# Running the backward blocks of a graph layer smallest first and finishing one block in each backward pass

**Profiler page.** One profiled execution on the slowest core, in us unless ns is written; L12 is line 12 of the kernel. 1 busy time (PEld: TensorE's weight loads), 2 busy tenths in 40 slices (PEclk: granted clock), 3 DMA queues, 4 the chain that ended last, 5 costly groups with the idle time before them and its releaser, 6 DMA issues.

```text
span 5369.2 us, 69789 instructions
## 1 busy us (share of the span) xinstructions
PE 4608.2 (86%) x11928; PEld 2301.5 (43%) x11928; DVE 2955.3 (55%) x7614; ACT 2123.6 (40%) x4933; POOL 3190.6 (59%) x3338
## 2 busy tenths in 40 slices
PE   8999978877777777778876889889898899998899
PEld 4444444444444444444443333333333333333666
DVE  8999746666666666677435333333333333333552
ACT  3444444444444444444444333333333333332721
POOL 0000047777777777777776777777777777776000
PEclk9999989999999999998997555655555555555999
DMA  6333344444444444445545333333333333334000
GB/s 204 150 148 148 153 166 156 149 149 149 150 158 153 156 156 156 155 155 162 183 151 130 105 105 105 105 105 105 105 105 105 105 105 105 105 105 90 0 28 20
DMA packets 222829, 677.30 MB, mean 126 GB/s; under 512 B 59525, under 2 KB 90819, under 8 KB 197626
## 3 DMA queue, kind: packets, MB, share of 16 engines
q0 software_dynamic: 159264, 435.11, 28.8%
q1 hardware_dynamic: 63450, 241.12, 11.5%
HBM read 461.19 MB, written 214.80 MB: 126 GB/s over the span
## 4 chain that ended last, share of the span: by engine, by line
PE 35%; POOL 28%; DMA 17%; issue 12%; DVE 4%; POOLq 2%; DVEq 1%; ACT 1%; SPq 0%; ACTq 0%
PE bank L1182 17%; POOL g_mem L384 16%; DMA g_mem<-table_f,rows_i 12%; PE bank L1241 10%; POOL stage L384 10%; PE bank L1331 3%; PE bank L1318 3%; DMA g_mem<-table_b,rows_i 3%; DVE acc_mem L941 2%; POOL w_mem L384 1%; DMA stage<-table_b,rows_i 1%; DVE h_mem L754 1%; POOLq L376 1%; PE bank L1174 1%; ACT oh_mem L440 1%
## 5 line engine op out<-in xcount | busy, mean ns | idle before, releaser
L941 DVE TENSOR_TENSOR acc_mem<-bank,acc_mem 128x257 f32 x3318 | 1410.3, 425 | 2044.9 <-PE bank L1241 1780.8
L1241 PE MATMUL bank<-g_mem,oh_mem 128*128 128x257 f32 x4984 | 1878.5, 487 | 590.4 <-DMA g_mem<-table_f,rows_i 325.7
L384 POOL DMA_INDIRECT g_mem<-table_f,rows_i x1659 | 1616.0, 974 | 1139.1 <-issue 894.1
L1241 PEld LDWEIGHTS bank<-g_mem,oh_mem 128*128 128x128 f32 x4984 | 962.4, 225 | 1611.4 <-DVE acc_mem L941 931.5
L440 ACT ACTIVATE oh_mem<-iota_f,loc_f 128x128 f32<-128x128 f32 x3332 | 993.9, 387 | 1602.0 <-DVE loc_f L915 1602.0
L1182 PE MATMUL bank<-w_mem,xts 128*128 128x512 f32 x3136 | 1455.5, 604 | 13.6 <-ACT stage L457 7.2
L457 ACT ACTIVATE stage<-bank 128x512 f32<-128x512 f32 x784 | 461.2, 594 | 1294.4 <-PE bank L1182 1282.0
L384 POOL DMA_INDIRECT g_mem<-table_b,rows_i x833 | 789.4, 948 | 260.7 <-issue 198.9
L1241 PE MATMUL bank<-stage,oh_mem 128*128 128x257 f32 x1460 | 841.0, 679 | 66.1 <-DMA stage<-table_b,rows_i 19.8
L1182 PEld LDWEIGHTS bank<-w_mem,xts 128*128 128x128 f32 x3136 | 599.9, 194 | 582.1 <-issue 544.4
L384 POOL DMA_INDIRECT stage<-table_b,rows_i x730 | 692.0, 948 | 222.4 <-issue 215.1
(11 more groups left out here) (183 smaller groups left out, 1565.5 us busy)
## 6 DMA issues: line engine op xcount, KB each, us to landing
table_f<-stage SPq DMA_DIRECT2D x98, 1024.0 KB, 3.8
table_b<-stage SPq DMA_DIRECT2D x98, 1024.0 KB, 4.5
g_mem<-table_f,rows_i POOLq DMA_INDIRECT x1659, 2.8
g_mem<-table_b,rows_i POOLq DMA_INDIRECT x833, 2.7
stage<-table_b,rows_i POOLq DMA_INDIRECT x730, 2.8
out<-h_mem SPq DMA_DIRECT2D x48, 128.0 KB, 1.7
w_mem<-in_wf SPq DMA_DIRECT2D x4, 1024.0 KB, 12.5
w_mem<-in_wb SPq DMA_DIRECT2D x2, 2048.0 KB, 13.4
```

Of the source, the lines that this page charges most:

```text
L384: g.indirect_dma_start(rows[:, s, 0:D], None, table, bass.IndirectOffsetOnAxis(rows_i[:, half, t:t + 1], 0)).then_inc(done, 16)
L941: v.tensor_tensor(to, ring[t % 4][:, 0:D + 1], to, ALU.add).then_inc(S["added"], count)
L1241: te.matmul(ring[t % 4][:, 0:D + 1], onehot[:, half, s, :], rows[:, at, :], start=True, stop=True).then_inc(S["mm_done"], count)
```

**Timings so far.**

| what | value |
|---|---|
| median of 3 runs | 5373.19 us (5371.35 to 5375.61) |
| profiled execution, its own time | 5370.96 us |
| its span in the profile | 5369.2 us |
| mean granted TensorE clock | 0.812 of full speed |
| busy: TensorE / GpSimd / VectorE / ScalarE | 4608.2 / 3190.6 / 2955.3 / 2123.6 us |
| the chain that ended last, by engine | PE 35%, POOL 28%, DMA 17%, issue 12%, DVE 4% |

**Computes.**

```python
# x (6250, 256); src, dst, etypes (206250,); Wf, Wb (16, 256, 256)
def _typed_pass(feat, W, bias, src_idx, dst_idx, etypes, norm_per_edge, n):
    proj = jnp.einsum('ni,rio->rno', feat, W)
    m = proj[etypes, src_idx] + bias
    m = m * norm_per_edge[:, None]
    return segment_sum(m, dst_idx, num_segments=n)
...
    norm_f = _inv_degree(dst, n)[dst]
    m_forward = _typed_pass(feat, Wf, forward_bias, src, dst, etypes, norm_f, n)
    norm_b = _inv_degree(src, n)[src]
    m_backward = _typed_pass(feat, Wb, backward_bias, dst, src, etypes, norm_b, n)
    s = feat @ loop_weight
    s = s + s + self_bias
    return s + m_forward + m_backward
...
    weights = (jnp.einsum('bsd,do->bso', x, wr) + br)[..., 0]
    k = max(1, int(CAPACITY * s))
    kk = k - 1 if k > 1 else 1
    _, idx = jax.lax.top_k(weights, k)
    sel_idx = idx[:, :kk]
    sel = jnp.take_along_axis(x, sel_idx[:, :, None], axis=1)
    h = jax.nn.gelu(jnp.einsum('bkd,dh->bkh', sel, w1) + b1)
    y = jnp.einsum('bkh,hd->bkd', h, w2) + b2
    ...
    return processed + x
...
x = x + _L0_gnn_ref(_layernorm(x), ...)
x = x + _L0_ffn_ref(_layernorm(x)[None], ...)[0]
```

**Modification.** The tile counts of the blocks are ranked, with a few small matmuls and compares ahead of the forward passes. The second sort takes its first 20 stages before the forward passes and so ends after 38 of them in place of 42. In the next two passes VectorE copies the sorted keys of each block to the place of its rank, one copy with register offsets for each tile of a pass. With the smallest blocks first, the blocks of rank 0 to k are finished after k+1 backward passes. From the second backward pass on, VectorE folds, normalizes and adds up one finished block in small steps after tiles 1 to 12, TensorE turns it after tile 16, routes it after tile 18, multiplies it by the first matrix after tiles 19 to 22 and by the second after tiles 25 and 26, and ScalarE does the GELU; the product is kept in the block's row of the sums. After the last pass come the last block, the threshold rounds and the combination of all blocks. The load of dst is issued after all of wf.

```diff
-    ROW_PASSES = 14
+    ROW_EARLY = 20
+    ROW_PASSES = 10
     MERGE_PASSES = 4
-    SPLIT = ROW_PASSES + 7 * MERGE_PASSES
+    SORTED = ROW_PASSES + 7 * MERGE_PASSES
+    SPLIT = SORTED + 2
+    MOST = (E + NB * PADS) // P
+    WINDOW = [MOST // (NB - k) for k in range(NB - 1)]
+    LAST_WINDOW = (MOST + 1) // 2
...
+    NORM_AT = 11
+    TURN_LATE, ROUTE_AT, HIDDEN_AT, OUT_AT = 16, 18, 19, 25
...
-                if r == 0:
-                    sp.dma_start(ends_i[0][0:EP, :], dst.rearrange("(p c) -> p c", c=EC)).then_inc(S["dst_in"], 16)
+            sp.dma_start(ends_i[0][0:EP, :], dst.rearrange("(p c) -> p c", c=EC)).then_inc(S["dst_in"], 16)
...
+            def finish_rank(k):
+
+                act.wait_ge(S["late_turned"], k + 1)
+                a_.activation(xts[:, 0, :, :].rearrange("p c n -> p (c n)"), ps_t[:, 0:KC * P], ACT.Copy).then_inc(S["late_xt"], 1)
+                for m in range(HC):
+                    act.wait_ge(S["hid_done"], HC * k + m + 1)
+                    a_.activation(hid[:, m, :], pj[m % 2][:, 0:P], ACT.Gelu_apprx_tanh,
+                                  bias=b1_sb[:, m:m + 1]).then_inc(S["hid_ready"], 1)
+
+            for half in range(2):
+                one_hots(PASSES + 1, half)
+            with act.Fori(PASSES + 1, 2 * PASSES - 1) as i:
+                finish_rank(i - PASSES - 1)
                 for half in range(2):
                     one_hots(i + 1, half)
...
+            for k in (NB - 2, NB - 1):
+                finish_rank(k)
...
+            for n in range(2 * ROW_EARLY):
+                row_half(n, skeys[:, 1, :])
...
+            def copy_window(n):
+
+                size = WINDOW[n] if n < NB - 1 else LAST_WINDOW
+                from_, to = places(4 * min(n, NB), 2)
+                link(v.tensor_copy(loose_i[:, bass.ds(to, size)], loose_i[:, bass.ds(from_ + NATURAL, size)]))
...
+            def windows(first):
+
+                def between(t):
+                    n = first + t
+                    if n <= NB:
+                        copy_window(n)
+                    elif n == NB + 1:
+                        end_windows()
+                    elif n < NB + 6:
+                        at = (n - NB - 2) * (KEYS // 4)
+                        v.tensor_copy(keys[:, PASSES * TILES + at:PASSES * TILES + at + KEYS // 4],
+                                      loose_i[:, at:at + KEYS // 4]).then_inc(S["windows"], 1)
+
+                return between
+
+            for a in range(2):
+                add_tiles(SORTED + a, windows(TILES * a), RING + a)
+            dve.wait_ge(S["windows"], 4)
...
+            def finish_rank(k, blk, n):
+
+                hb = h[:, bass.ds(blk, 1), :].rearrange("p a d -> p (a d)")
+                sums = acc[:, bass.ds(blk, 1), :].rearrange("p a c -> p (a c)")
+                var1 = mv1[:, 1:2]
+                if n == 1:
+                    step(v.tensor_scalar(inv1, sums[:, D:D + 1], 1.0, None, ALU.max),
+                         v.tensor_scalar(has1, sums[:, D:D + 1], 1.0, None, ALU.min))
+                elif n == 2:
+                    step(v.reciprocal(inv1, inv1))
+                    step(v.tensor_tensor(inv1, inv1, has1, ALU.mult))
+                elif n == 3:
+                    step(v.scalar_tensor_tensor(out=hb, in0=sums[:, 0:D], scalar=inv1, in1=hb, op0=ALU.mult, op1=ALU.add))
+                elif n == 4:
+                    step(v.scalar_tensor_tensor(out=hb, in0=bias_bc[:, 0, :], scalar=has[:, 0, bass.ds(blk, 1)], in1=hb,
+                                                op0=ALU.mult, op1=ALU.add))
+                elif n == 5:
+                    step(v.scalar_tensor_tensor(out=hb, in0=bias_bc[:, 1, :], scalar=has1, in1=hb, op0=ALU.mult, op1=ALU.add))
+                elif n == 6:
+                    step(v.bn_stats(stats1, hb))
+                    step(v.bn_aggr(mv1, stats1))
+                elif n == 7:
+                    step(v.tensor_scalar(neg1, mv1[:, 0:1], -1.0, None, ALU.mult),
+                         v.tensor_scalar(var1, var1, 1.0, EPS, ALU.mult, ALU.add))
+                    step(v.tensor_scalar(tmp1.bitcast(I32), var1.bitcast(I32), 1, None, ALU.logical_shift_right))
+                    step(v.tensor_scalar(rstd1.bitcast(I32), tmp1.bitcast(I32), -1.0, float(0x5F3759DF), ALU.mult, ALU.add))
+                elif n < NORM_AT:
+                    step(v.tensor_tensor(tmp1, rstd1, rstd1, ALU.mult))
+                    step(v.tensor_tensor(tmp1, tmp1, var1, ALU.mult))
+                    step(v.tensor_scalar(tmp1, tmp1, -0.5, 1.5, ALU.mult, ALU.add))
+                    step(v.tensor_tensor(rstd1, rstd1, tmp1, ALU.mult))
+                elif n == NORM_AT:
+                    if not isinstance(k, int) or k > 0:
+                        dve.wait_ge(S["late_turned"], k)
+                    v.tensor_scalar(xh[:, 1, :], hb, neg1, rstd1, ALU.add, ALU.mult).then_inc(S["late_xh"], 1)
+                elif n == NORM_AT + 1:
+                    dve.wait_ge(S["late_xh"], k + 1)
+                    step(v.tensor_tensor(hb, hb, xh[:, 1, :], ALU.add))
+                    end_steps()
+
+            def keep_rank(k, blk):
+
+                dve.wait_ge(S["wt_done"], k + 1)
+                v.tensor_scalar(wts[:, bass.ds(blk, 1)], ps_s[:, bass.ds(k, 1)], br_sb[:, 0:1], 0.0, ALU.add, ALU.add).then_inc(S["y_kept"], 1)
+                dve.wait_ge(S["y_done"], k + 1)
+                v.tensor_tensor(acc[:, bass.ds(blk, 1), 0:D].rearrange("p a d -> p (a d)"), ps_y, bias_bc[:, 3, :],
+                                ALU.add).then_inc(S["y_kept"], 1)
+
+            def next_ranks(i):
+
+                v.tensor_copy(blk_i[0:1, 0, HALF:HALF + 2], order_b[0:1, bass.ds(i + 1 - PASSES, 2)]).then_inc(S["rank_next"], 1)
+
+            def add_backward(i, tiles, finishing=True, keeping=True):
+
+                for half in range(2):
+                    blocks = load_blocks(i, half, 2 if finishing and half == 0 else 0)
+                    if half == 0 and finishing:
+                        kept, ended = blocks[HALF:HALF + 2]
+                    for s in range(min(HALF, tiles - half * HALF)):
+                        t = half * HALF + s
+                        add_tile(i, t, blocks[s], TILES - t if t == tiles - 1 else 1)
+                        if finishing and t in (0, 1, 3):
+                            dve.wait_ge(S["added"], TILES * i + t + 5)
+                        if finishing and t == 0 and keeping:
+                            keep_rank(i - PASSES - 2, kept)
+                            dve.wait_ge(S["y_kept"], 2 * (i - PASSES))
+                        if finishing and t > 0:
+                            finish_rank(i - PASSES - 1, ended, t)
...
-            dve.wait_ge(S["h_ready"], 3 * NB + 1)
-            fold_scales(1)
-            with dve.Fori(0, NB // CHUNK) as c:
-                rows = fold_sums(c)
-                step(*[fold_bias(1, c * CHUNK + b) for b in range(CHUNK)])
-                step(*[v.bn_stats(stats2[:, b, :], rows[b]) for b in range(CHUNK)])
-                step(*[v.bn_aggr(mv[:, b, :], stats2[:, b, :]) for b in range(CHUNK)])
-                step(v.tensor_copy(lt[:, 0:CHUNK], mv[:, 0:CHUNK, 1]))
-                finish_statistics(mv[:, 0:CHUNK, 0], lt[:, 0:CHUNK], mneg[:, bass.ds(c * CHUNK, CHUNK)],
...
+            keep_rank(NB - 2, kept)
+            for n in range(1, NORM_AT + 2):
+                finish_rank(NB - 1, ended, n)
...
+            dve.wait_ge(S["y_done"], NB)
+            link(v.tensor_tensor(acc[:, bass.ds(ended, 1), 0:D].rearrange("p a d -> p (a d)"), ps_y, bias_bc[:, 3, :], ALU.add))
+            with dve.Fori(0, NB // CHUNK) as c:
+                for b in range(CHUNK):
+                    hb = h[:, bass.ds(c * CHUNK + b, 1), :].rearrange("p a d -> p (a d)")
+                    v.scalar_tensor_tensor(out=hb, in0=acc[:, bass.ds(c * CHUNK + b, 1), 0:D].rearrange("p a d -> p (a d)"),
+                                           scalar=wsel[:, bass.ds(c * CHUNK + b, 1)], in1=hb,
...
+            pe.wait_ge(S["rank_ready"], 1)
+            te.matmul(ps_rank[0:NB, 0:2 * NB], lt[0:NB, :], has[0:NB, :, :].rearrange("p a b -> p (a b)"),
+                      start=True, stop=True).then_inc(S["rank_done"], 1)
...
+            def turn_late(k):
+
+                pe.wait_ge(S["y_kept"], 2 * k + 2)
+                pe.wait_ge(S["late_xh"], k + 1)
+                for c in range(KC):
+                    last = te.transpose(ps_t[:, c * P:(c + 1) * P], xh[:, 1, c * P:(c + 1) * P], ident[:, :])
+                last.then_inc(S["late_turned"], 1)
+
+            def router(k):
+
+                pe.wait_ge(S["late_xt"], k + 1)
+                for c in range(KC):
+                    last = te.matmul(ps_s[:, bass.ds(k, 1)], xts[:, 0, c, :], wr_sb[:, c:c + 1], start=c == 0, stop=c == KC - 1)
                 last.then_inc(S["wt_done"], 1)
 
+            def hidden(k, m):
+
+                pe.wait_ge(S["hid_ready"], HC * k + max(m, 1))
```

(200 more changed lines are left out.)

114 lines of the change are left out of this document (41 added, 73 removed).

**Effect.** The kernel now needs 5.8% less time.

The changed kernel takes 5061.28 us (median of 4 runs, 5058.33 to 5062.97) against 5373.55 us of the kernel before (4 runs), a ratio of 0.9418 with a 95% interval of 0.9402 to 0.9435: 312.3 us less. The profiled execution took 5059.74 us, with a span of 5058.0 us.

What follows compares the result with a forecast made beforehand. The prediction took GpSimd's gathers to pace the backward passes at 42.4 us each. From 5373 us it took 320 for the moved ending and added 25 for preparation and 50 for pass losses: 5128 us, range 5045 to 5260 us.

Steps and rivals of the forecast that it cites:

- what is removed: After the last backward tile: of some 409 us of ending, about 90 us stay, which removes about 320 us.
- the gathers pace the backward passes: Backward passes: GpSimd issues one gather each 1.25 us, so a pass of 34 tiles lasts 42.4 us.
- the clock would rise and make room: Backward passes: TensorE's granted clock rises from 0.56 at a load of 0.74, so the gathers keep the pace.
- The dear case: Backward passes: clock stays at 0.56, TensorE paces at 56 us a pass, about 5730 us; chance of slower 0.08.
- the added costs: Before and in the passes: 25 us for ranks, early sort stages and window copies, 50 us lost over the passes.
- ranks, early sort stages and window copies: New work on ordering the blocks: an estimated 25 us added.
- about 1 us lost in each pass: Backward passes: bursts and VectorE's steps cost about 1 us a pass, 50 us in all.
- The ending: After the last pass: one block, the rounds, 49 combining steps, handoffs and the last store stay, about 90 us.
- The threshold rounds: After the last pass: the rounds stay and take at most 36 us.
- combining the blocks: End of the kernel: 49 combining steps at 0.41 us, 20 us.
- The one block that is finished after the last pass: After the last pass: about 10 us with its folding and 10 us in TensorE.
- handoffs and the last store: End of the kernel: counted within the about 90 us that stay, with no size of their own given.

**Why the prediction was right, and which of its terms were not.**

**The main cause: an ending of 411 us became one of 92 us, and the passes that took its work did not get longer.** From the last addition of the backward passes to the end, the kernel spent 411.4 us before and spends 92.0 us after. All else together grew by 8.3 us. With the new order of the blocks alone, and the old ending, the kernel took 5374.49 us against 5372.17 us, the same within the spread of the runs: the order makes an early finish possible and is worth nothing by itself. The prediction had put what is removed at about 320 us; it was 319.4 us.

**That the gathers pace the backward passes was right.** The prediction read one gather every 1.25 us from GpSimd's rows. After the change it is 800 gathers in 1000 us, the same. With the feed-forward products left out of the passes the kernel took 5059.92 us, with them 5061.28 us; with the gathers of every second backward tile left out it took 4811.83 us (one run), and gathers that followed a pause of 10 us, with nothing under way, still started 1.25 us apart. The Trainium skill, "DMA: Bandwidth & Descriptors", section "SWDGE vs HWDGE vs iDMA", says that a DMA issued from GpSimd has its descriptors computed there in software. This trace agrees in that each gather keeps GpSimd busy for 0.95 us, with all gathers and with every second one left out.

**That the clock would rise and make room came true, but not as the step had it.** The prediction compared a load of 0.74 over a whole new pass with a load of 0.78 in the forward passes, where the granted clock was 0.97, and expected the clock to rise likewise. It rose to 0.75 on average (3000 to 4000 us), and the average hides two levels: the products came in one half of a pass, and it rose there. Four stretches of the kernel after, each about half a pass, the first without products and the next with them (length; busy PE, PEld, DVE, ACT, POOL; clock, DMA share, GB/s):

```profile
4113.00:4133.00 20.00, 17.56 (x33) 7.32 (x33) 12.21 (x47) 8.37 (x19) 15.13 (x17) 0.57 0.37 105
4133.00:4156.00 23.00, 18.43 (x92) 13.70 (x91) 9.61 (x33) 11.59 (x28) 17.36 (x19) 0.98 0.36 106
4156.00:4176.00 20.00, 18.87 (x33) 8.20 (x33) 12.04 (x46) 8.37 (x19) 15.11 (x16) 0.50 0.36 105
4176.00:4198.00 22.00, 18.71 (x92) 14.21 (x90) 8.97 (x30) 11.59 (x28) 16.68 (x18) 0.93 0.37 104
```

The half with the products runs near 2.4 GHz, the other near 1.2 GHz. That is enough: at the low level the sums take 710.8 us for 646 tiles, 1.10 us each, still under the 1.25 us of a gather; at the high level 0.64 us, so 17 tiles and the 8.2 us of products take about 19 us of the 21 us that 17 gathers take. At the low level the same half would need some 35 us (an estimate: 17 x 1.10 us and twice 8.2 us). The Trainium skill, "TensorE: Matmul & The Clock Gate", part 1 on the HAM clock gate, says that the low level is the default and activity lifts it. The trace agrees: from 3000 to 4600 us the mean clock was 0.62 without the products in the passes and 0.76 with them. The dear case that the prediction named, a clock that stays at 0.56 so that TensorE becomes the pace at about 5730 us, did not come.

**The terms that failed are the added costs.** The prediction added 25 us for ranks, early sort stages and window copies, and 50 us for about 1 us lost in each pass. Measured are 8.2 us in place of these 75 us: 3.3 us until the backward passes start (2861.9 to 2865.2 us), 2.8 us over all 49 of them up to the last gather, or 0.06 us a pass, and 2.1 us behind the last gather. The error was to price work by its busy time, or by a guess, without asking which engine had to wait for it. The early sort stages fill idle time of VectorE ahead of the forward passes, as these stretches before and after show (length; busy PE, PEld, DVE, ACT, POOL; clock, DMA share, GB/s):

```profile
560.00:720.00 160.00, 160.00 (x402) 72.67 (x401) 86.15 (x83) 67.14 (x124) 0.00 (x0) 1.00 0.35 145
```

```profile
560.00:720.00 160.00, 160.00 (x402) 72.57 (x401) 137.82 (x164) 67.32 (x124) 0.00 (x0) 1.00 0.36 148
```

VectorE is busy for 51.7 us more, while the first forward gather moved only from 731.54 to 732.39 us. The copies that bring the sorted keys into the new order take 0.27 us each and stand in 0.48 us of idle issue:

```profile
L995 DVE COPY h_mem<-h_mem x50 | 13.7, 273 | 23.8 <-issue 23.8
```

They fit between two tiles almost whole, but not quite: 63 gathers began in 85 us there, where 66 had, and three gathers at about 1.3 us are about what the backward passes start late by. The steps that finish a block lie between additions that come every 1.25 us. Since the gathers keep their pace, the time that a tile loses there is won back; that this happens within the same pass is argued and not shown. The two terms were put too high by 67 us, which is why 5061 us came out and not 5128 us.

**The ending came out right by errors that cancel, which is luck.** About 90 us were forecast and 92.0 us measured. The threshold rounds took 34 us of the 36 us allowed, and combining the blocks took the 20 us forecast. The one block that is finished after the last pass was put at 20 us and cost 13.6 us until the rounds could begin, since its two products run mostly under the first two rounds. But handoffs and the last store had only some 14 us left in that sum, and the stores take 24 us after the last combining step.

**What to carry to other kernels.**

Where one engine paces a loop at a steady rate, work for the others that fits into its period can be free, as here, so look for a serial stage behind the loop whose parts become ready one by one, and arrange the data so that they do in a known order. Price added work by the idle time of the engine that gets it and by who waits for it, not by its length: here 8.2 us of products a pass cost nothing that could be told from zero, and the same products computed twice cost 1.6 us a pass. When an ending shrinks, ask what it had been hiding, above all the stores.

**What the runs showed of the hardware beyond what was expected.**

**The stores now set the last 44 us, and by the rows it is SyncE's issuing that paces them.** From the last stretches of the kernel after (columns as above):

```profile
5014.00:5034.00 20.00, 0.00 (x0) 0.00 (x0) 19.57 (x49) 0.00 (x0) 0.00 (x0) 0.50 0.45 151
5034.00:5058.00 24.00, 0.00 (x0) 0.00 (x0) 0.00 (x0) 0.00 (x0) 0.00 (x0) 0.50 0.42 142
```

No engine computes in the last 24 us; the DMA engines move the output of 6.4 MB (6250 x 256 x 4 bytes) at 151 and then 142 GB/s. VectorE combines a block every 0.40 us, but SyncE issues the 48 full stores in 38.67 us, one each 0.81 us. The page's row of these stores is the same for both kernels (count, size, median us from issue to landing):

```profile
out<-h_mem SPq DMA_DIRECT2D x48, 128.0 KB, 1.7
```

A store in the long train lands no later than before, when four were issued at a time, and four in a row take SyncE 2.68 us now and 2.67 us before. So the stores do not queue up behind one another, and by these rows the rate at which SyncE issues them is the limit; whether a second issuing engine would shorten the drain was not tried. In the kernel before, the blocks were combined four at a time under the feed-forward groups, and the last combining step ended 4.3 us before the end of the span.

**TensorE's clock changes its level twice in each of the passes looked at.** The four stretches of about half a pass each, shown above, alternate between 0.50 to 0.57 and 0.93 to 0.98, so a mean of 0.75 describes neither half.

**ScalarE changes its tables twice a pass and nobody waits.** From 3000 to 4600 us of the kernel after:

```profile
L518 ACT ACT_TABLE_LOAD x38 | 48.8, 1283 | 0.7
L521 ACT ACT_TABLE_LOAD x37 | 47.5, 1283 | 0.7
```

The Trainium skill, "ScalarE: Activation LUTs", section "What ACT_TABLE_LOAD costs", gives about 1283 ns for the load itself, and the trace has just that. The section adds a drain of about 1380 ns; no such drain shows ahead of a load here, as all 38 loads of the first row, and all 37 of the second, have only 0.7 us of idle time before them. The two loads, 2.6 us a pass, lie in ScalarE's idle time: the kernel without the GELU in its passes has no such load from 3000 to 4600 us, and it was no faster (5059.92 us against 5061.28 us).
